# A graph kernel that stores a difference in two parts and loads both, where it stored the sum and split it twice

## The edit

The edge stage stores `d_hi` and `d_lo` as two arrays in HBM in place of `d_t`. Each waits until its part is made, and the instruction that makes the part of the next block waits until the store of this one has landed. The product stage loads both arrays straight into `hi` and `lo`, two transfers per block in place of one; the tile `dt` and both split instructions go, and TensorE waits for the loads.

```diff
 # edge stage, SyncE
 def store_diff(b, s, q):
-    hold(sp, a_dsb, b + 1, sp_gate)
-    sp.dma_start(diff_t[bass.ds(b, 1), :, :].rearrange("o p c -> (o p) c"),
-                 d_t[:, s % 2, :, :].rearrange("p a e -> p (a e)")).then_inc(a_dout[s % 2], 16)
+    hold(sp, a_dhi, b + 1, sp_gate)
+    sp.dma_start(diff_hi[bass.ds(b, 1), :, :].rearrange("o p c -> (o p) c"),
+                 d_hi[:, :, :].rearrange("p a e -> p (a e)").bitcast(FP32)).then_inc(a_dout[0], 16)
+    hold(sp, a_dlo, b + 1, sp_gate)
+    sp.dma_start(diff_lo[bass.ds(b, 1), :, :].rearrange("o p c -> (o p) c"),
+                 d_lo[:, :, :].rearrange("p a e -> p (a e)").bitcast(FP32)).then_inc(a_dout[1], 16)
 # edge stage, VectorE
 dve.wait_ge(a_dhi, b + 1)
+wait_reuse(dve, a_dout[1], 16 * b)
 nc.vector.tensor_tensor(d_lo[:, :, :], d_t[:, s % 2, :, :], d_hi[:, :, :].bitcast(FP32), ALU.subtract
 # edge stage, ScalarE
 act.wait_ge(a_dps, b + 1)
-wait_reuse(act, a_dout[s % 2], 16 * used_before(q, s))
 wait_reuse(act, a_dlo, b - 1)
...
 act.wait_ge(a_dsb, b + 1)
+wait_reuse(act, a_dout[0], 16 * b)
 wait_reuse(act, a_sps, b)
 nc.scalar.activation(d_hi[:, :, :], d_t[:, s % 2, :, :], ACT.Copy).then_inc(a_dhi, 1)
 # product stage, SyncE
 def load(b, s, q):
-    hold(sp, b_lo, b - 1, sp_gate)
-    sp.dma_start(dt[:, s, :, :].rearrange("p a e -> p (a e)"),
-                 diff_t[bass.ds(b, 1), :, :].rearrange("o p c -> (o p) c")).then_inc(b_load[s], 16)
+    hold(sp, b_u, TB * NQ * (b - 1), sp_gate)
+    for part, of in ((hi, diff_hi), (lo, diff_lo)):
+        sp.dma_start(part[:, s, :, :].rearrange("p a e -> p (a e)").bitcast(FP32),
+                     of[bass.ds(b, 1), :, :].rearrange("o p c -> (o p) c")).then_inc(b_load[s], 16)
 # product stage, GpSimd and ScalarE: both split(b, s, q) and their turns go
-    nc.gpsimd.tensor_tensor(lo[:, s, :, :], dt[:, s, :, :], hi[:, s, :, :].bitcast(FP32), ALU.subtract
-                            ).then_inc(b_lo, 1)
...
-    nc.scalar.activation(hi[:, s, :, :], dt[:, s, :, :], ACT.Copy).then_inc(b_hi, 1)
 # product stage, TensorE
-pe.wait_ge(b_hi, b + 1)
-pe.wait_ge(b_lo, b + 1)
+pe.wait_ge(b_load[s], 32 * (q + 1))
```

More of the change, by code:

```diff
@@ L90, in build @@
           W1, b1, W2, b2, Wc, bc, out):
-    diff_t = nc.dram_tensor("diff_t", (EB, P, A * BLK), FP32).ap()
+    diff_hi = nc.dram_tensor("diff_hi", (EB, P, A * BLK), FP32).ap()
+    diff_lo = nc.dram_tensor("diff_lo", (EB, P, A * BLK), FP32).ap()
     scores = nc.dram_tensor("scores", (2 * H, EP), FP32).ap()
@@ L371, in _ @@
                     for s in range(2):
-                        hold(sp, a_dout[s], 16 * ((EB + 1 - s) // 2), sp_gate)
+                        hold(sp, a_dout[s], 16 * EB, sp_gate)
                         hold(sp, a_sout[s], 32 * ((EB + 1 - s) // 2), sp_gate)
@@ L1020, in build @@
         b_mask = [sem(f"b_mask{s}") for s in range(2)]
-        b_hi = sem("b_hi")
-        b_lo = sem("b_lo")
         b_u = sem("b_u")
@@ L1043, in build @@
             mask = sb("mask", [P, 2, BLK], BF16, stack=ph)
-            dt = sb("dt", [P, 2, A, BLK], stack=ph)
             hi = sb("hi", [P, 2, A, BLK], FP32R, stack=ph)
@@ L1077, in _ @@
                     nc.gpsimd.memset(pfx[:, 1, :, BLK - 1:BLK], 0.0).then_inc(b_pad, 1)
-                    def split(b, s, q):
-                        hold(pool, b_hi, b + 1, pool_gate)
-                        hold(pool, b_u, TB * NQ * (b - 1), pool_gate)
-                        nc.gpsimd.tensor_tensor(lo[:, s, :, :], dt[:, s, :, :], hi[:, s, :, :].bitcast(FP32), ALU.subtract
-                                                ).then_inc(b_lo, 1)
                     def fetch(b, s, q):
@@ L1115, in _ @@
                     hold(pool, b_pad, 3, pool_gate)
-                    pipeline(pool, EB, 2, 2, [(4, finish), (0, split), (2, fetch), (4, put)])
+                    pipeline(pool, EB, 2, 2, [(4, finish), (2, fetch), (4, put)])
                     hold(pool, b_out[0], 16 * TB * ((EB + 1) // 2), pool_gate)
@@ L1121, in _ @@
                 def _(act):
-                    def split(b, s, q):
-                        act.wait_ge(b_load[s], 16 * (q + 1))
-                        wait_reuse(act, b_u, TB * NQ * (b - 1))
-                        nc.scalar.activation(hi[:, s, :, :], dt[:, s, :, :], ACT.Copy).then_inc(b_hi, 1)
                     def init(b, s, q, tiles):
@@ L1166, in init_late @@
                         init(b, s, q, (3,))
-                    pipeline(act, EB, 2, 2, [(0, split), (1, init_early), (4, square_early), (1, init_mid), (4, square_late),
+                    pipeline(act, EB, 2, 2, [(1, init_early), (4, square_early), (1, init_mid), (4, square_late),
                                              (1, init_late), (3, evacuate)])
```

## What the kernel has to compute

```python
h = jnp.einsum('nf,hfd->hnd', x, W)          # 8 heads, 256 x 256 each
a_s = jnp.einsum('hnd,hd->hn', h, att_src)
a_d = jnp.einsum('hnd,hd->hn', h, att_dst)
e = jax.nn.leaky_relu(a_s[:, src] + a_d[:, dst], NEG_SLOPE)
...
alpha = ex / den[dst]
out = jax.ops.segment_sum(h_h[src] * alpha[:, None], dst, num_segments=N)
```

## Where the time went without the edit

| what | before |
|---|---|
| median of 3 runs | 3302.74 us (3302.24 to 3303.91) |
| profiled execution, its time | 3302.45 us |
| its span in the profile | 3300.7 us |
| edge stage, about | 0 to 690 us |
| softmax stage, about | 690 to 798 us |
| product stage, about | 798 to 1960 us |
| PE busy (share of the span) | 2891.1 us (88%) |
| DVE, POOL, ACT busy | 2565.6, 2027.7, 1798.2 us |
| DMA moved | 603.35 MB, mean 183 GB/s |

### Its profile

One profiled execution on the slowest core, in us unless ns is written; L12 is line 12 of the kernel. 1 busy time (PEld: TensorE's weight loads), 2 busy tenths in 40 slices (PEclk: granted clock), 3 DMA queues, 4 the chain that ended last, 5 costly groups with the idle time before them and its releaser, 6 DMA issues. The chain is left out here.

```text
span 3300.7 us, 69930 instructions
## 1 busy us (share of the span) xinstructions
PE 2891.1 (88%) x16568; PEld 2412.4 (73%) x16568; DVE 2565.6 (78%) x6251; ACT 1798.2 (54%) x4294; POOL 2027.7 (61%) x2092
## 2 busy tenths in 40 slices
PE   6999999944999999999999966888865557999998
PEld 5888888833888888888888856777764555777776
DVE  6888888876777777777777756999984556888887
ACT  3887887851233333333333325777764555777777
POOL 6677677612455555555555555666657776777775
PEclk7999999976999999999999988999996668999999
DMA  7888888830112121212121217999977886777776
GB/s 225 282 285 288 286 283 286 283 110 29 50 61 67 60 67 61 66 60 66 61 65 62 67 43 258 340 341 338 343 280 199 228 224 183 233 232 232 234 231 207
DMA packets 265359, 603.35 MB, mean 183 GB/s; under 512 B 41735, under 2 KB 137625, under 8 KB 265172
## 3 DMA queue, kind: packets, MB, share of 16 engines
q1 hardware_dynamic: 199006, 463.56, 40.8%
q0 software_dynamic: 65856, 139.12, 15.6%
q10 hardware_dynamic: 438, 0.00, 0.0%
HBM read 408.85 MB, written 236.48 MB: 196 GB/s over the span
## 5 line engine op out<-in xcount | busy, mean ns | idle before, releaser
L1183 DVE SCALAR_TENSOR_TENSOR acc<-bank,beta_cols_sb,acc 128x256 f32<-128x256 f32 x1176 | 506.1, 478 | 284.0 <-PE bank L1249 267.3
L1247 PE MATMUL bank<-w_hi,hi 128*128 128x512 f32 x1568 | 615.2, 392 | 12.1 <-POOL lo L1082 12.1
L1249 PE MATMUL bank<-w_hi,lo 128*128 128x512 f32 x1568 | 611.3, 390 | 0.0
L1248 PE MATMUL bank<-w_lo,hi 128*128 128x512 f32 x1568 | 611.0, 390 | 0.0
L1710 POOL DMA_INDIRECT gin_e<-gcn_tab,lidx_e x392 | 410.9, 1048 | 121.2 <-issue 104.9
L1132 ACT ACTIVATE acc<-bank,beta_cols_sb 128x256 f32<-128x256 f32 x392 | 164.8, 474 | 567.1 <-PE bank L1249 556.0
L1738 PE MATMUL bank<-wc,rt_e 128*128 128x256 f32 x1568 | 392.4, 393 | 0.0
L1247 PEld LDWEIGHTS bank<-w_hi,hi 128*128 128x128 f32 x1568 | 295.0, 188 | 72.1 <-issue 12.3
L1249 PEld LDWEIGHTS bank<-w_hi,lo 128*128 128x128 f32 x1568 | 294.8, 188 | 61.7
L1248 PEld LDWEIGHTS bank<-w_lo,hi 128*128 128x128 f32 x1568 | 295.1, 188 | 59.8
L1738 PEld LDWEIGHTS bank<-wc,rt_e 128*128 128x128 f32 x1568 | 282.8, 190 | 75.4 <-issue 44.6
(11 more groups left out here) (261 smaller groups left out, 7612.9 us busy)
## 6 DMA issues: line engine op xcount, KB each, us to landing
node_tab<-nrow SPq DMA_DIRECT2D x98, 520.0 KB, 4.0
rin<-node_tab SPq DMA_DIRECT2D x98, 520.0 KB, 6.7
x_tab<-xo SPq DMA_DIRECT2D x98, 520.0 KB, 5.6
xn<-in_x SPq DMA_DIRECT2D x98, 512.0 KB, 5.2
xin<-in_x SPq DMA_DIRECT2D x98, 512.0 KB, 7.3
x1in<-x_tab SPq DMA_DIRECT2D x98, 512.0 KB
out_x<-xo_e SPq DMA_DIRECT2D x98, 512.0 KB, 2.7
gcn_tab<-trow SPq DMA_DIRECT2D x49, 520.0 KB
```

Of the source, the lines that this page charges most:

```text
L1183: nc.vector.scalar_tensor_tensor(acc[:, t % 2, h, :], bank[n][:, h * D:(h + 1) * D], beta_cols_sb[:, 2 * n + h, bass.ds(u, 1)], acc[:, t % ...
L1247: nc.tensor.matmul(bank[n][:, :], hi[:, s, a, e], w_hi[:, a, w], start=a == 0, stop=False)
L1248: nc.tensor.matmul(bank[n][:, :], hi[:, s, a, e], w_lo[:, a, w], start=False, stop=False)
L1249: last = nc.tensor.matmul(bank[n][:, :], lo[:, s, a, e], w_hi[:, a, w], start=False, stop=a == A - 1)
```

## Measured

The edit cost 0.91% of the run time.

| what | before | after |
|---|---|---|
| median | 3302.49 us (4 runs, 3300.74 to 3303.91) | 3332.33 us (4 runs, 3324.87 to 3336.84) |
| after / before | | 1.0091 (95% interval 1.0079 to 1.0103) |
| profiled execution, its time and span | 3302.45, 3300.7 us | 3336.84, 3335.1 us |
| DMA moved | 603.35 MB | 654.74 MB |
| POOL, ACT busy | 2027.7, 1798.2 us | 1908.7, 1761.8 us |

The change made the kernel 29.8 us slower by the medians. GpSimd and ScalarE lost the work that was taken from them, and none of that shortened the run.

What follows compares the result with a forecast made beforehand. TensorE was taken to bound both stages, busy 96% in the edge stage and without a gap in the product stage. 24 us lost in the edge stage, less 3 us gained, gave 3324 us, between 3297 and 3370 us.

Steps and rivals of the forecast that it cites:

- the side and the place: Edge stage loses 24 us, product stage gains 3 us once; chance of slower by over 0.2% is 0.52.
- the 4.9 and 6.3 us between store and reuse: Edge stage: time from high store's issue until ScalarE rewrites the high part, and until the low part is rewritten.
- 6.8 us for the low store: Edge stage: 5.2 us, as a 512 KB load takes, plus 1.6 us for the added 0.52 MB.
- The mechanism: Edge stage: single buffers make ScalarE and VectorE wait for stores; both feed TensorE, which has 4% to give.
- this term: Edge stage: waits for the single buffers cost 0.5 us in 48 blocks, 24 us lost.
- The missing time: Edge stage: ScalarE waits 0.3 us and VectorE 0.5 us; 0.5 us taken in each of 48 blocks.
- 12.9 us of DMA work: Edge stage: 14% more bytes raise a block's DMA work from 11.3 us to 12.9 of 13.3 us.
- Which part counts: Edge stage: ScalarE waits 0.3 us for the high part's store, VectorE 0.5 us for the low part's.
- the sum for both: Edge stage: waits for high and low parts together taken as 0.5 us in 48 blocks, 24 us lost.
- the work taken from ScalarE and GpSimd: Product stage: one copy and one subtraction removed per block; TensorE never waits for them except at the start.
- The gain at the start: Product stage: TensorE starts when the second load lands, some 0.5 us after the first; about 3 us gained, once.
- The way to the other side: Edge stage: stores land sooner than loads, only the start gain stays, 3300 us; chance of faster by over 0.2% 0.12.

## Afterwards

### Why the prediction was right on the side and the place, and which terms were off

The change stores the high and the low part of an edge difference from single buffers, where the kernel before stored their sum from two, and lets the product stage load both parts in place of splitting the sum. It was forecast to cost time: 3324 us, measured 3332.33 against 3302.49 (ratio 1.0091, 1.0079 to 1.0103).

**The main cause.** A block's split may not overwrite `d_hi` and `d_lo` until their stores have landed, and SyncE issues those stores so late in its order that only 5 to 6 us are left for a transfer that takes 4.7 us (the one store of the sum) to 6.3 us (the low part's) in the median. VectorE and ScalarE wait, TensorE waits behind them for `hid_lo`, which VectorE makes right behind `d_lo`, and a block of the edge stage takes 13.93 us where it took 13.30: 30.3 us over 48 blocks. TensorE's wait for `hid_lo` in that stage is 36.6 us where it was 9.2, which is 27.4 of them. With two buffers for each part and all else as changed, the kernel took 3305.45 us and a block 13.30. With single buffers and only the two stores moved ahead in SyncE's order, it took 3303.84 us. Two different ways of giving the stores time take the loss away, so the wait for stores that land late is shown to be its cause.

**The wait itself.** The forecast set the 4.9 and 6.3 us between store and reuse against 5.2 us, the median of loads on the same queue, and 6.8 us for the low store; it found 0.3 us missing for the high part and 0.5 for the low one, and took 0.5 us in 48 blocks, 24 us. The mechanism was right and this term too small: the block grew by 0.63 us. On average the waits were as forecast, 0.24 us a block on ScalarE (12.0 us over 49) and 0.49 on VectorE (24.2 over 49), but TensorE's own wait grew by 0.57 us a block (27.4 over 48), and the sum had no term for TensorE's clock, which fell twice from 2.4 to 1.2 GHz behind such waits, some 3 us in all (an estimate, worked out in the last section). The missing time was also taken as a constant, but a store's landing varies: in a kernel with the old edge stage it took 3.8 to 5.9 us from 200 to 600 us, median 4.7. The waits come in 18 blocks for the high and in 32 for the low part, up to 1.4 and 2.4 us long, rather than as half a microsecond in every one.

**The part of the added bytes.** The forecast let the low store end 1.6 us later for its 0.52 MB and counted 12.9 us of DMA work in a block of 13.3. Neither is needed for the loss. With the low store left out, so that the edge stage moved the bytes of the kernel before, the single high buffer alone gave 3336.36 us; with all the bytes and two buffers the engines moved 327 GB/s at a share of 0.92, and a block took 13.30 us as before.

**Which part counts.** The forecast had both fall short, the low one more. With two buffers for the low part alone the kernel took 3352.2 us, with two for the high part alone 3325.44 us. Either one holds the block, and the high one held it more. That step of the forecast failed: by its own terms the high part alone would cost 0.3 us in 48 blocks, 14 us, and it cost 49.1 us beside a low store from two buffers and 33.7 us with no low store at all. So it is partly luck that the sum for both came within 9 us of the measured time. Why two low buffers are worse than none is open in part: TensorE's clock fell six times there, twice in the changed kernel, which at an estimated 1.5 us each is 6 of the 20 us between them.

**The product stage.** That the work taken from ScalarE and GpSimd is off the path was right: TensorE does 1905 matmuls in 400 us before and after. The gain at the start was put at 3 us and was 2.2 (4.7 us from load to first product, 6.8 before); the second load lands about 1.3 us behind the first there, where 0.5 was forecast (it is issued 0.39 us later and takes 4.1 us to land in this stage, in the median, against 3.2). The gain never reached the time: with the changed product stage and the old edge stage the kernel took 3305.06 us against 3303.08 (ratio 1.0005, 0.9995 to 1.0014).

**The way to the other side.** Stores that land sooner than loads, with both buffers free in time, would have left 3300 us. The one store of the old edge stage does land a little sooner than the loads beside it, 4.7 us against 5.0 in the median, and that lies just inside the 4.9 us; its spread, up to 5.9 us, lies outside.

The Trainium skill, in "Trainium Kernel Development and Optimization", section Best Practices, lists double-buffering, to overlap DMA with compute. The runs agree, with 3305.45 us for two buffers and 3332.33 for one; and they show that it is one way of two, as 3303.84 us came from the single buffers.

### What to carry to other kernels

Before a tile becomes the source of a store, ask three things of the timeline: when the store is issued (in a queue that waits in order, that may be long after the tile is made, here some 7 us), how long it takes to land with its spread, and when the tile is next written. Here the room was near the median landing time (4.9 us against 4.7), and the loss came even with no bytes added. In such a case give the tile a second buffer, or move the store to just behind the instruction that makes its source. Work taken from engines that nobody waits for bought at most 2 us here, and it should not be paid for with a new wait on the engines that feed the busy one.

### What the runs showed of the hardware that was not expected

With the old edge stage and the changed product stage, from 200 to 600 us, where the DMA engines are at a share of 0.83, one and the same store of 512 KB landed in 3.8 us at the shortest, 4.7 in the median and 5.9 at the longest. Over the whole edge stage it was 3.1 to 7.1 us; the 3.1 fell behind 650 us, where the share is 0.46. The Trainium skill, "DMA: Bandwidth & Descriptors", section Anatomy of one DMA, gives about 2.0 us and the bytes at 436 GB/s for transfers that GpSimd issues; carried over to this store, which SyncE issues, that makes an estimate of 3.2 us. The shortest landing, 3.1 us, is near it; the median is half as long again.

TensorE's granted clock fell behind some of the waits. These are two windows of the kernel that stored the high part alone, from its single buffer:

```profile
236.00:237.00 1.00, 0.58 (x5) 0.34 (x3) 0.90 (x3) 1.00 (x6) 0.93 (x1) 1.00 0.46 131
...
238.00:239.00 1.00, 1.00 (x7) 1.00 (x6) 0.94 (x3) 1.00 (x6) 0.70 (x2) 0.50 0.86 349
```

TensorE had stood idle for 1.35 us until 235.51, waiting for `hid_lo`; from about 237.5 to 240.8 us the clock was 0.50 (1.2 GHz), and matmuls that had followed each other every 0.12 us did so every 0.21. From 100 us to the end of the edge stage there are six such falls, of some 3.4 us each, in this kernel and in the one with two low buffers, two in the changed kernel and in the one with two high buffers, and none in the four kernels in which nobody waits for a store. All stand within some 2 us behind a wait of 1.2 to 2.6 us for `hid_lo`, but not every such wait has one behind it: after 1.89 us until 221.05 the clock stayed at 1.00. A fall costs about 1.5 us, an estimate from these figures (3.4 us times 1 less 0.12/0.21). So a late store is paid twice in a part of the blocks, by the wait and by the slower products behind it.

The last stage of the kernel, which the change does not touch, runs about 0.8% slower in all traces of kernels with the changed product stage. These are its windows before, and then after, at the same place in the stage:

```profile
2855.20:3255.20 400.00, 400.00 (x1918) 289.57 (x1918) 350.66 (x1257) 315.43 (x591) 310.03 (x296) 1.00 0.74 233
```

```profile
2885.60:3285.60 400.00, 400.00 (x1903) 287.39 (x1901) 348.25 (x1242) 313.14 (x586) 302.95 (x296) 1.00 0.74 231
```

TensorE is busy without a gap in both, at the same clock, and does 1918 matmuls in one and 1903 in the other. From first to last, the instructions of its mixing step take 529.6 us before and 533.7 after, and 532.6 to 534.4 in the six experiments. These 4 us are more than the gain at the start of the product stage, and that gain is mostly spent before: from the first product to the first instruction of the mixing step it is 1956.8 us before and 1958.6 after. The cause was not looked for, and there is one trace of the kernel before to compare with.
